# Sixteen-row transfers for the position tables, padding keys from staged rows, and a start-up, a middle and a final step in one order

**Profiler page.** One profiled execution on the slowest core, in us unless ns is written; L12 is line 12 of the kernel. 1 busy time (PEld: TensorE's weight loads), 2 busy tenths in 40 slices (PEclk: granted clock), 3 DMA queues, 4 the chain that ended last, 5 costly groups with the idle time before them and its releaser, 6 DMA issues.

```text
span 830.0 us, 15751 instructions
## 1 busy us (share of the span) xinstructions
PE 698.6 (84%) x5734; PEld 612.0 (74%) x5734; DVE 416.8 (50%) x1077; ACT 327.8 (39%) x734; POOL 152.7 (18%) x251
## 2 busy tenths in 40 slices
PE   4037998998998999898998998886877999999990
PEld 3035876886887877786886886775766999999990
DVE  1046156577577685577578576544253222222213
ACT  2051352553554543362462553342452344444430
POOL 4002001011131230031032030132025112111120
PEclk9555588998999997897999997895897999999995
DMA  3372512502513403221422513685032111111117
GB/s 86 88 149 72 102 34 65 89 22 74 88 38 94 78 25 90 29 76 39 79 78 59 91 37 107 187 255 165 6 106 77 36 40 43 40 45 39 45 33 234
DMA packets 45087, 65.15 MB, mean 78 GB/s; under 512 B 7384, under 2 KB 33915, under 8 KB 44755
## 3 DMA queue, kind: packets, MB, share of 16 engines
q1 hardware_dynamic: 41219, 56.33, 27.8%
q0 software_dynamic: 3792, 7.81, 2.8%
HBM read 25.40 MB, written 11.05 MB: 44 GB/s over the span
## 4 chain that ended last, share of the span: by engine, by line
PE 68%; DVE 12%; DMA 6%; issue 5%; SPq 4%; POOL 3%; ACT 2%; DVEq 0%; ACTq 0%; POOLq 0%
PE ps L1992 9%; PE ps L1640 6%; PE ps L1641 6%; PE ps L1975 6%; PE ps L1976 6%; PE ps L1684 4%; PE ps L1856 4%; PE ps L1751 3%; PE ps L1727 3%; PE ps L1766 3%; DVE max_rows_a L1174 3%; SPq L385 3%; PE ps L1804 2%; PE ps L1897 2%; PE ps L1875 2%
## 5 line engine op out<-in xcount | busy, mean ns | idle before, releaser
L1975 PE MATMUL ps<-rows_t,w_tile 97*128 97x128 f32 x468 | 92.7, 280 | 1.0 <-DVE rows_t L1429 1.0
L1976 PE MATMUL ps<-rows_t,w_tile 96*128 96x128 f32 x468 | 91.8, 278 | 0.0
L1992 PE MATMUL ps<-w_exp,hid_t 128*128 x468 | 87.1, 338 | 2.9 <-issue 1.5
L1992 PEld LDWEIGHTS ps<-w_exp,hid_t 128*128 128x128 f32 x468 | 78.6, 197 | 4.7 <-issue 4.5
L1420 DVE COPY w_tile<-w_exp 96x768 f32 x39 | 21.8, 559 | 109.5 <-PE ps L1976 100.0
L1975 PEld LDWEIGHTS ps<-rows_t,w_tile 97*128 97x128 f32 x468 | 74.4, 195 | 2.2 <-DVE rows_t L1429 2.1
L1976 PEld LDWEIGHTS ps<-rows_t,w_tile 96*128 96x128 f32 x468 | 72.3, 194 | 0.0
L866 ACT ACTIVATE probs_a<-ps 98x392 f32<-98x392 f32 x96 | 47.9, 499 | 59.2 <-PE ps L1754 58.1
L1684 PE MATMUL ps<-s_q,rel_w 128*128 128x96 f32 x256 | 40.9, 305 | 33.9 <-ACT v_a L834 33.6
L1247 DVE TENSOR_REDUCE max_b<-ps 128x3 f32<-128x384 f32 x96 | 49.0, 548 | 32.3 <-PE ps L1875 30.9
L680 POOL DMA_INDIRECT y_dram<-y_out,tile_x x39 | 37.7, 967 | 142.1 <-DVE y_out L1437 138.8
(11 more groups left out here) (248 smaller groups left out, 1596.1 us busy)
## 6 DMA issues: line engine op xcount, KB each, us to landing
w_exp<-in_e_w SPq DMA_DIRECT2D x16, 576.0 KB
s_q<-staged_a SPq DMA_DIRECT2D x64, 96.0 KB, 4.4
ks_a<-staged_a SPq DMA_DIRECT2D x32, 192.0 KB, 3.4
qs_b<-staged_b SPq DMA_DIRECT2D x32, 192.0 KB, 3.0
ks_b<-staged_b SPq DMA_DIRECT2D x32, 192.0 KB, 3.3
tile_x<-xs_dram SPq DMA_DIRECT2D x39, 97.0 KB, 1.9
w_exp<-y_dram SPq DMA_DIRECT2D x8, 384.0 KB, 6.3
x_in<-in_x SPq DMA_DIRECT2D x8, 192.0 KB, 3.3
```

What stands on the lines that cost most here:

```text
L1975: pe.matmul(dst, w1_tile[t % 2][:, 0, cols], rows_t[t % 2][:, 0, :], start=True, stop=False)
L1976: ins = pe.matmul(dst, w1_tile[t % 2][0:DC, 1, cols], rows_t[t % 2][0:DC, 1, :], start=False, stop=True)
L1992: ins = pe.matmul(TILE_Y[:, 0:D], hid_t[t % 2][:, f, :], w_exp[:, bass.ds(e, 1), 2 * MLP + f * D:2 * MLP + (f + 1) * D].rearrange("p e d - ...
```

**Old kernel.**

- median of 3 runs: 825.97 us (816.98, 825.97, 826.22)
- profiled execution: 831.82 us, span 830.0 us
- PE busy: 698.6 us (84%)
- DVE, ACT, POOL busy: 416.8, 327.8, 152.7 us
- chain that ended last: PE 68%, DVE 12%, DMA 6%, issue 5%, SPq 4%
- PE busy 17 to 51 us: 0.65 us
- PE busy 120 to 830 us: 630.86 us of 710
- position tables: 2 transfers of 768 KB, 2 of 128 KB
- MLP weights w_fc1, w_fc2: 576 KB each

**Reference program.**

```python
# x: (8, 16, 16, 192), HEADS 12, HD 16, WS 14: padded to 28x28, cut into four 14x14 windows
qkv = win.reshape(Bn, N, D) @ qkv_w + qkv_b          # a padded pixel has the key qkv_b
attn = einsum('bqc,bkc->bqk', q * scale, k)
rel_h = einsum('bhwc,hkc->bhwk', r_q, rel_pos_h[coords])
rel_w = einsum('bhwc,wkc->bhwk', r_q, rel_pos_w[coords])
attn = softmax(attn + rel_h[..., None] + rel_w[..., None, :])
out = einsum('bqk,bkc->bqc', attn, v) @ proj_w + proj_b
x = shortcut + out
x = x + gelu(_layer_norm(x) @ fc1_w + fc1_b) @ fc2_w + fc2_b
t = t + attention_b(layer_norm(t))                   # causal, 12 heads
t = t + experts(layer_norm(t))                       # top 2 of 8
```

**Modification.** The tables were loaded by four transfers that each copied 16 source rows to four blocks of 16 partitions; now each block has its own transfer, sixteen in all. The key bias was gathered element by element into `pad_keys`, split there, and copied over 32 partitions and 196 columns by ScalarE (L809). Now it comes as 96 rows of 2 values; ScalarE writes the high half over 2x196 columns of `staged_b`, VectorE the low half, and four transfers put the rows into `ks_a`. The small loads are issued ahead of the tables, and the one-hot rows of `ks_b` move from `row_loads` to the head of the MLP loads. `step` becomes three functions: `ramp` for steps 0 and 1, `step`, and `drain` for step 8. They hold the same pieces in the same order, less those that have no image there.

```diff
-        def run(step):
+        def run(ramp, step, drain):
             for s in range(B + 1):
-                step(image(s, 0), image(s, 1), image(s, 2), image(s, 3))
+                now = ramp if s < 2 else step if s < B else drain
+                now(image(s, 0), image(s, 1), image(s, 2), image(s, 3))
-        rel_loads = tuple((dst[s:s + SLOT], four(a["rel_tables"][s:s + HD, at])) for dst, at in (
-            (rel_raw, slice(0, 24)), (rel_rest, slice(24, 2 * WS))) for s in (0, SLOT))
+        rel_loads = tuple((dst[s + r:s + r + HD], a["rel_tables"][s:s + HD, at]) for dst, at in (
+            (rel_raw, slice(0, 24)), (rel_rest, slice(24, 2 * WS))) for s in (0, SLOT) for r in range(0, SLOT, HD))
         mid_loads = ((slot_rows[:, 0:KEYS], a["slot_rows"][REL:SLOT]), (mask_pixels, a["slot_rows_q"][MAXROW + 1:SLOT]),
-                     (v_bias, a["v_bias"]),
-                     *((pad_keys[r:r + REL:2, :].rearrange("p (h e) -> p h e", e=2),
-                        a["k_bias"].rearrange("(h c) e -> c h e", c=HD)) for r in (0, 1, SLOT, SLOT + 1)))
+                     (pad_bias[:, :], a["k_bias"].rearrange("(h d) e -> d h e", d=HD)), (v_bias, a["v_bias"]))
-                     *each_slot(ks_a, slot_rows, KEYS), *each_slot(ks_b, slot_rows, TOK))
+                     *each_slot(ks_a, slot_rows, KEYS))
-        mlp_loads = (*by_packs(w_out_a, a["w_out_a"]), (w_fc1[:, :, :], a["w_fc1"]), (b_fc1[:, :], a["b_fc1"]),
+        mlp_loads = (*each_slot(ks_b, slot_rows, TOK), *by_packs(w_out_a, a["w_out_a"]), ...
+        ROWS_IN = ROW_LOADS + 64
@@ sync
+            for dst, src in mid_loads:
+                sp.dma_start(dst, src).then_inc(mid_in, 16)
             for dst, src in rel_loads:
                 sp.dma_start(dst, src).then_inc(rel_in, 16)
             sp.dma_start(x_in[1][:, :, :], a["x"][1]).then_inc(x_loaded[1], 16)
-            sp.wait_ge(fixed, 1)
-            for dst, src in mid_loads:
-                sp.dma_start(dst, src).then_inc(mid_in, 16)
+            def pad_rows(i):
+                if i == 0:
+                    sp.wait_ge(pad_set, 2)
+                    for part in range(2):
+                        for r in (0, SLOT):
+                            sp.dma_start(ks_a[r + part:r + 2 * HD:2, :, TOK:KEYS].bitcast(F32),
+                                         staged_b[:, 2 + 2 * part:4 + 2 * part, 0:WIN]).then_inc(rows_in, 16)
             def key_rows(i):
                 if i == 0:
                     sp.wait_ge(rows_set, 1)
                     sp.wait_ge(rows_clear, 1)
-                    sp.wait_ge(rel_set, 4)
@@ sync, ramp: the same order for image 0 (a)
+                    queries_in_a(i)
...
+                    keys_in_a(i)
+                    pad_rows(i)
+                    key_rows(i)
...
+                    mlp_weights(i)
@@ scalar: keys_a, then pads_high, pad_values, tables_high (before: tables_high, pad_values, pad_columns)
-                    for r in (0, SLOT):
-                        ins = ac.copy(ks_a[r:r + REL, :, TOK:KEYS], pad_keys[r:r + REL, :].unsqueeze(2).to_broadcast(
-                            [REL, HEADS, WIN]))
-                    ins.then_inc(pad_set, 1)
+                    ac.wait_ge(mid_in, MID_IN)
+                    ac.activation(staged_b[:, 2:4, 0:WIN].bitcast(F32R), pad_bias[:, :].unsqueeze(2).to_broadcast(
+                        [DC, 2, WIN]), ACT.Copy, scale=SCALE_A).then_inc(pad_set, 1)
@@ vector: low_keys_a, then pads_low, tables_low
-            def pads(i): ...
+                    dv.wait_ge(pad_set, 1)
+                    dv.scalar_tensor_tensor(out=staged_b[:, 4:6, 0:WIN].bitcast(F32R), in0=pad_bias[:, :].unsqueeze(
+                        2).to_broadcast([DC, 2, WIN]), scalar=SCALE_A, in1=staged_b[:, 2:4, 0:WIN], op0=ALU.mult,
+                                            op1=ALU.subtract).then_inc(pad_set, 1)
@@ tensor, max_a(0) of image 0
-                            pe.wait_ge(pad_set, 2)
                             pe.wait_ge(rows_in, ROWS_IN)
```

More of the change, by code:

```diff
@@ L191, in layers @@
             pack_a = sb("pack_a", [P, TOK])
-            signs = sb("signs", [P, 4])
-            pad_keys = sb("pad_keys", [P, HEADS])
-            pad_hi = sb("pad_hi", [P, HEADS], F32R)
+            pad_bias = sb("pad_bias", [DC, 2])
             max_rows_a = sb("max_rows_a", [P, 3, HEADS])
@@ L338, in layers @@
                        *rows_and_bias(w_qkv_a[:, :, 2 * D:3 * D], a["w_qkv_a"][:, :, 2 * D:3 * D]))
-        def four(src):
-            return src.unsqueeze(0).to_broadcast([4, *src.shape])
-        rel_loads = tuple((dst[s:s + SLOT], four(a["rel_tables"][s:s + HD, at])) for dst, at in (
-            (rel_raw, slice(0, 24)), (rel_rest, slice(24, 2 * WS))) for s in (0, SLOT))
+        rel_loads = tuple((dst[s + r:s + r + HD], a["rel_tables"][s:s + HD, at]) for dst, at in (
+            (rel_raw, slice(0, 24)), (rel_rest, slice(24, 2 * WS))) for s in (0, SLOT) for r in range(0, SLOT, HD))
         mid_loads = ((slot_rows[:, 0:KEYS], a["slot_rows"][REL:SLOT]), (mask_pixels, a["slot_rows_q"][MAXROW + 1:SLOT]),
-                     (v_bias, a["v_bias"]),
-                     *((pad_keys[r:r + REL:2, :].rearrange("p (h e) -> p h e", e=2),
-                        a["k_bias"].rearrange("(h c) e -> c h e", c=HD)) for r in (0, 1, SLOT, SLOT + 1)))
+                     (pad_bias[:, :], a["k_bias"].rearrange("(h d) e -> d h e", d=HD)), (v_bias, a["v_bias"]))
         row_loads = ((qs_a[MAXROW + 1:SLOT, :, :].bitcast(F32), slot_rows[0:SLOT - MAXROW - 1, KEYS:KEYS + TOK].unsqueeze(
                           1).to_broadcast([SLOT - MAXROW - 1, HEADS, TOK])),
-                     *each_slot(ks_a, slot_rows, KEYS), *each_slot(ks_b, slot_rows, TOK))
+                     *each_slot(ks_a, slot_rows, KEYS))
         def by_packs(dst, src):
@@ L360, in by_packs @@
                 (dst[r + HD:r + REL, 1], src[r + HD:r + REL, 0]) for r in range(0, P, REL)]
-        mlp_loads = (*by_packs(w_out_a, a["w_out_a"]), (w_fc1[:, :, :], a["w_fc1"]), (b_fc1[:, :], a["b_fc1"]),
+        mlp_loads = (*each_slot(ks_b, slot_rows, TOK), *by_packs(w_out_a, a["w_out_a"]), (w_fc1[:, :, :], a["w_fc1"]), (b_fc1[:, :], a["b_fc1"]),
                      (w_fc2[:, :, :], a["w_fc2"]), (b_fc2[:, :], a["b_fc2"][:, 0:D]))
@@ L367, in layers @@
         route_loads = ((before[:, :], a["before"]), (steps[:, :], a["starts"]), (number[:, :], a["numbers"]))
-        IDENT_IN, FIRST_IN, REL_IN, MID_IN, ROWS_IN, MLP_IN, LATE_IN, ROUTE_IN = (16 * len(loads) for loads in (
+        IDENT_IN, FIRST_IN, REL_IN, MID_IN, ROW_LOADS, MLP_IN, LATE_IN, ROUTE_IN = (16 * len(loads) for loads in (
             ident_loads, first_loads, rel_loads, mid_loads, row_loads, mlp_loads, late_loads, route_loads))
+        ROWS_IN = ROW_LOADS + 64
         block = ctx.enter_context(nc.Block("attention"))
@@ L511, in tokens_in, with ramp, drain @@
                 sp.dma_start(t2_all[:, :, :], t2_dram).then_inc(t2_in, 16)
-            def step(a, b, c, d):
+            def ramp(a, b, c, d):
+                for i in b:
+                    row_a(i)
+                for i in a:
+                    queries_in_a(i)
+                for i in b:
+                    late_weights(i)
+                    route_weights(i)
+                for i in a:
+                    keys_in_a(i)
+                    pad_rows(i)
+                    key_rows(i)
+                for i in b:
+                    next_x(i)
+                for i in a:
+                    mlp_weights(i)
+            def step(a, b, c, d):
+                for i in c:
+                    queries_in_b(i)
+                for i in b:
+                    row_a(i)
+                for i in c:
+                    keys_in_b(i)
+                for i in a:
+                    queries_in_a(i)
+                for i in c:
+                    row_b(i)
+                for i in a:
+                    keys_in_a(i)
+                for i in b:
+                    next_x(i)
+                for i in c:
+                    clear_row_b(i)
+                    store_t2(i)
+                    spare_tile(i)
+            def drain(a, b, c, d):
                 for i in c:
@@ L521, in step @@
                     expert_weights(0)(i)
-                for i in a:
-                    queries_in_a(i)
-                for i in b:
                     expert_weights(1)(i)
@@ L529, in step @@
                 for i in b:
[L530 to L535, removed]
                     expert_weights(3)(i)
@@ L539, in step @@
                     expert_weights(5)(i)
-                for i in a:
-                    mlp_weights(i)
                 for i in c:
@@ L544, in step @@
                     store_t2(i)
-                    spare_tile(i)
             def last(c, d, e):
@@ L565, in last @@
                     tile_rows(t)
-            run(step)
+            run(ramp, step, drain)
             last(range(B - 1, B), range(B - 2, B - 1), range(B - 1, B))
@@ L584, in _ @@
```

(352 more changed lines are left out.)

**After the run.** Change in run time: -3.4%.

| | before | after |
|---|---|---|
| median | 826.1 us (816.98 to 827.68, 4 runs) | 798.61 us (791.7 to 807.65, 4 runs) |
| ratio, 95% interval | | 0.9661 (0.9556 to 0.9767) |
| profiled execution, span | 831.82 us, 830.0 us | 791.7 us, 789.9 us |

The change made the kernel faster, by 27.5 us between the medians; the interval allows 19 to 37 us. Launches of one kernel spread over some 20 us here (807.05 to 831.34 us in 19 of the kernel before), so single times say little and the traces have to carry the argument. Some launches run at a lower mean clock and take longer (807.65 us at 0.889 beside 791.7 us at 0.906, both of the kernel after); ratios and their intervals are taken without these, medians with them.

A forecast was written before the change was run, and what follows sets the result against it. In the first 65 us no engine was the limit; table and key-bias transfers were. First maxima at 41 instead of 64.5 us gain 23 us, less 3 lost, so 20 net: 805 us, range 793 to 814.

The forecast's parts named there:

- About a quarter of the engines carries the four-block transfers: Start-up, 17 to 30 us: table transfers keep engines 26% busy at 62 GB/s, against 83% and 163 GB/s for ordinary transfers.
- Two transfers hold it back: Image 0's positions, not before 51.27 us, wait for padding keys gathered element by element (44.7 us) and tables (41.77 us).
- 28 + 13.2 = 41 us: Start-up: queries in at about 28 us, then 13.2 us from first position matmul to first matmul of the maxima.
- a few us: Start-up: time allowed for the query rows to land after eight issues of 7.55 us, in at about 28 us.
- should just make it: New key and padding rows behind the queries: about 2 MB need 13 us at 163 GB/s, just within the 13.2 us.
- 3 us lost: Store of image 0's maxima behind MLP weights: 1.15 MB takes 7 us, of which the next projections hide about 4.
- 20 us net: Whole kernel: the 23 us gained at the first maxima, less 3 us given back at the store of the maxima.
- the start's shift passes to the end: Steps after start-up: they keep their order and give nothing; a chain bound by TensorE passes the shift on.

**Why the prediction was right in time and half wrong in cause.**

Main cause. The four table transfers of the old kernel, each four blocks of 16 rows, ran on about a quarter of the DMA engines: a share of 0.26 and 62 GB/s from 17 to 30 us, with four of the tables' 12 KB packets in flight for 97% of that time. With 16-row transfers the share in that stretch was 1.04, at 131 GB/s, and 16 of the same packets were in flight for 86% of their way. The position tables landed at 41.8 us instead of 24.3, and everything behind them in the same queue was late too. With the sixteen-row transfers alone in the old kernel the matmuls for the maxima of image 0 (the first maxima, below) began at 43.1 us instead of 64.5 and the kernel took 797.96 us; with the four-block transfers put back into the changed kernel it took 818.38 us and they began at 62.7 us.

"About a quarter of the engines carries the four-block transfers" was right, and it was the step that carried the sum. A transfer of the same form that read no row twice was as slow (share 0.31, tables at 42.9 us), so repeated reading is not the reason; plain weight transfers of 576 KB landed 4.8 us after their issue, so size is not either. In both four-block kernels run afterwards the count of the tables' 12 KB packets was as in the old kernel, 4.03 in flight on the mean from 17 to 30 us, whether rows were read four times or once; with 16-row transfers in the old kernel it was 15.0 on the mean from their first packet to their last (6.1 to 16.9 us). The trace does not name the engine of a packet; four engines of 16 for a four-block transfer, and all of them for one of 16 rows, are read from these counts and from the shares of 0.26 and 0.31 beside 1.04. Why the form of four blocks goes with four packets at a time is not shown.

"Two transfers hold it back", the tables and the element-by-element gather of the key bias for the padding keys, was the step that failed: it took the gather for a second cause, and it was held up by the first. The gather had the largest piece of the chain, 15.12 us, but only because it stood behind the tables: in the old kernel with sixteen-row tables the same four gathers took 2.57 us to issue instead of 14.83 and landed at 23.4 us, and that kernel was as fast (797.96 us) as the one with the whole change (799.71 us on the same chip), within the scatter. Taking the gather away while the four-block tables stayed moved the first maxima by only 1.8 us, from 64.5 to 62.7 us.

"28 + 13.2 = 41 us" put the queries' landing at 28 us and the first maxima 13.2 us of work later; it was 3.8 us short of the measured 44.8. The issues were cheaper than thought (7.3 us for sixteen table transfers against 10, 5.14 us for eight of queries against 7.55), but the queries landed at 30.1 us, 10 us after their last issue ended (20.07) where "a few us" were allowed: 2.1 us. Another 1.5 us or so went on the key and padding rows behind the queries, which "should just make it" with about 2 MB: the last vector piece for the queries ended at 43.24 us, and PE waited for the one-hot rows of `ks_a` until 44.80. What `ks_a` waited for was 2712 KB, in four transfers of 192 KB, four of 147 and two of 678; at the 163 GB/s that the prediction took, that is 17 us and not 13.

"3 us lost", because the store of image 0's row of maxima would stand close behind the MLP weights in the queue, was wrong: 13.98 us passed from the first maxima to that store, as against 14.00 before. The weights had been issued 10 us earlier (last at 48.5 us), and the matmul that needs the row began 2.8 us after the store was issued in both kernels. The two errors of 4 and 3 us cancel, which is luck: 20 us net was forecast and 19.7 us measured at that store.

The kernel took 798.61 us where 805 was forecast, a gain of 27.5 us by the medians. On another chip, with 13 launches of the old kernel beside 4 of the new, the ratio was 0.9753 (0.9612 to 0.9895), a gain of some 20 us. The traces give no cause in the change for what goes beyond the start-up. From the store of image 0's row of maxima to the end the first pair of traces differs by 20.4 us. Counted in steps from one image's row of maxima to the next, 7.4 us lie in the first step, 3.4 in the fourth and 8.0 in the fifth. In a second trace of the changed kernel the first two of these were gone (63.3 and 62.5 us, against 62.7 and 62.6 before), and the fifth step, slow in the old kernel (68.3 us), took 60.3 and 59.1 us in two kernels that start as late: the changed one with the four-block tables, and the one started 19 us late. In the first trace of the changed kernel the clock returned to full at 67.5 us, and in the second, where it did at 85.4 us, the mean clock from 60 to 100 us was 0.60 instead of 0.82, with 18.3 us more from the row of maxima to the end. Started 19 us late, the changed kernel took 817.94 us, the same as the kernel before (ratio 1.0035, 0.998 to 1.0089): that the start's shift passes to the end was right. So what is shown is the earlier start, 19.7 us in the first pair of traces and 22.6 in the second; the interval of the result (19 to 37 us) holds both. The rest of the 27.5 us is of the size of the scatter between launches, and whether a few us of it hang on the earlier start is open; what sets the scatter was not tried.

The division of the steps into three functions gives nothing that shows: PE's instructions are the same in the same order, and the old kernel with the sixteen-row tables alone, undivided, was as fast.

**What to carry to other kernels.**

Look at the share of the DMA engines in a stretch where an engine waits for a load: a share near a quarter with work queued was, here, the transfer's form and not its size. Cutting the four transfers into sixteen of 16 rows cost 0.46 us of issue each and brought the tables in at 24.3 us instead of 41.8. The transfer with the longest piece in the chain may only be standing behind the slow one in the queue, so mend the one ahead first. Where launches scatter by 20 us, compare the time of one early event in the traces, and delay the faster kernel by the difference to see whether anything else was gained.

**What was not expected of the hardware.**

Issues behind the slow transfers were slow too: the eight issues of queries took 5.14 us in the changed kernel and 23.43 and 21.75 us behind four-block tables, and the four gathers 14.83 us behind them instead of 2.57.

TensorE worked long without a pause at the lower clock. In the kernel before it was busy for 39.12 of the 40 us from 80 to 120 us at a mean granted clock of 0.63, and for all of the time from 84 to 100 us at 0.50. In the second trace of that kernel it was busy for all 40 us from 80 to 120 us at 0.50. In two traces of the changed kernel the clock came back at 67.5 and at 85.4 us, in the same work.
